# Graph layers of a small network: search tiles of layer 0 regrouped between the products, node gathers of 128 rows

## What was changed

The search runs one chunk ahead, in runs of 1, 9, 1 and 3 tiles: one between products 0 and 1, nine between products 1 and 2 (after the transposes of the next chunk's attributes), one between products 2 and 3, three after product 3. VectorE makes the comparison rows for the chunk after next before the third reduction instead of after all four, and the loads of them move along. ScalarE takes the signs in the same runs. The transposes for the relation carries move from behind chunk 3 into chunk 4, and those of the search result from before chunk 26 into chunk 27. The node stage's buffers get 128 partitions, and its gathers take 128 rows instead of 125 (the last three are not used).

```diff
--- before.py
+++ after.py
@@ -303,7 +303,8 @@
                     return got if f is None else got.rearrange("p (c f) -> p c f", f=f)
             raise AssertionError("no room")
 
-        nr = [dense(NPART, DG * GROUP_ROW, GROUP_ROW) for _ in range(4)]
+        nr_all = [dense(P, DG * GROUP_ROW, GROUP_ROW) for _ in range(4)]
+        nr = [ap[0:NPART, :, :] for ap in nr_all]
         hn = dense(NPART, DC * HID, HID)
         ht = dense(P, T4 * NPART)
         x1t = dense(P, T8 * NPART)
@@ -535,18 +536,17 @@
             load0(0)
             load0(1)
             load_all(2)
-            load_all(3)
             sp.wait_ge(no_group_made, 1)
             sp.dma_start(d_grp[EP:EP + P, :], no_group[:, :]).then_inc(no_group_stored, 16)
             sp.dma_start(d_a1[EP:EP + P, :], no_group[:, AT[1]:AT[1] + SLOTS[1]]).then_inc(no_group_stored, 16)
             for k in range(CHUNKS + 1):
                 if k + 2 < CHUNKS:
                     load0(k + 2)
-                if k + 4 < CHUNKS:
-                    load_all(k + 4)
+                if k + 3 < CHUNKS:
+                    load_all(k + 3)
                 if k:
                     store(L0, 0, k - 1)
-                if k == CHUNKS - 3:
+                if k == CHUNKS - 1:
                     sp.wait_ge(last_rows_ready, 1)
                     sp.dma_start(d_last_u, last_rows[:, :].rearrange("u (g m) -> u g m", g=TURNS)) \
                         .then_inc(last_stored, 16)
@@ -684,8 +684,8 @@
                 above(pool, D["z"], k - 3)
                 for c in range(DG):
                     pool.indirect_dma_start(
-                        out=nr[s][:, c, :], out_offset=None, in_=d_grp[:, :],
-                        in_offset=bass.IndirectOffsetOnAxis(ap=gidx[0:NPART, k * DG + c:k * DG + c + 1], axis=0),
+                        out=nr_all[s][:, c, :], out_offset=None, in_=d_grp[:, :],
+                        in_offset=bass.IndirectOffsetOnAxis(ap=gidx[:, k * DG + c:k * DG + c + 1], axis=0),
                     ).then_inc(D["in"][s], 16)
 
         @block.tensor
@@ -740,7 +740,6 @@
 
             carry_turns(0)
             carry_turns(1)
-            search(1, range(K))
 
             def group_carry_turns(n):
 
@@ -774,30 +773,40 @@
 
             def layer0(k):
                 pe.wait_ge(L0["turned_sb"], k + 1)
-                for g in range(GROUPS):
+
+                def product(g):
                     products(L0, k, g, turned[k % 2], w0).then_inc(L0["msg"], 1)
-                    if k + 2 < CHUNKS:
-                        search(k + 2, range(4 * g, 4 * g + group_tiles(g)))
-                    if g == 1 and k + 1 < CHUNKS:
-                        turn_chunk(L0, (k + 1) % 2, (k + 1) // 2)
-
-            pe.wait_ge(carried, 2)
-            turn_chunk(L0, 0, 0)
-            for k in range(CHUNKS - 2):
-                layer0(k)
-                if k == RELATIONS - 1:
-                    pe.wait_ge(L0["turned_sb"], k + 2)
+
+                def search_next(a, b):
+                    if k + 1 < CHUNKS:
+                        search(k + 1, range(a, b))
+
+                product(0)
+                search_next(0, 1)
+                product(1)
+                if k == RELATIONS:
                     pe.wait_ge(groups_marked, 2)
                     pe.transpose(ps_turn[:, 0:P], group_whole[:, :], ident[:, :]).then_inc(group_whole_turned, 1)
                     pe.wait_ge(carried, 3)
                     carry_turns(2)
                     carry_turns(3)
                     pe.wait_ge(carried, 4)
-            pe.wait_ge(last_ready, 1)
-            for g in range(TURNS):
-                mm = pe.transpose(ps_hist[0:TU, g * P:(g + 1) * P], last_f[:, g * TU:(g + 1) * TU], ident[:, :])
-            mm.then_inc(last_turned, 1)
-            for k in range(CHUNKS - 2, CHUNKS):
+                if k + 1 < CHUNKS:
+                    turn_chunk(L0, (k + 1) % 2, (k + 1) // 2)
+                else:
+                    pe.wait_ge(last_ready, 1)
+                    for g in range(TURNS):
+                        mm = pe.transpose(ps_hist[0:TU, g * P:(g + 1) * P], last_f[:, g * TU:(g + 1) * TU], ident[:, :])
+                    mm.then_inc(last_turned, 1)
+                search_next(1, 10)
+                product(2)
+                search_next(10, 11)
+                product(3)
+                search_next(11, K)
+
+            pe.wait_ge(carried, 2)
+            turn_chunk(L0, 0, 0)
+            for k in range(CHUNKS):
                 layer0(k)
             group_carry_turns(0)
 
@@ -958,7 +967,7 @@
                                bias=query[:, u:u + 1], scale=-1.0, accum_out=sign_sum[:, u:u + 1]) \
                     .then_inc(signed, 1)
 
-            for u in range(2 * K):
+            for u in range(K):
                 sign(u)
 
             act.wait_ge(weights_in, 16 * 33)
@@ -1001,29 +1010,27 @@
 
             def layer0(k):
                 j, i = k % 2, k // 2
-                tiles = range((k + 2) * K, (k + 3) * K) if k + 2 < CHUNKS else range(0)
+                tiles = range((k + 1) * K, (k + 2) * K) if k + 1 < CHUNKS else range(0)
                 if k + 1 < CHUNKS:
                     pad_chunk(k + 1)
-                for u in tiles[:8]:
+                for u in tiles[:1]:
                     sign(u)
                 if k + 1 < CHUNKS:
                     copy_turns(L0, k + 1, turned[(k + 1) % 2], 4 * k)
+                for u in tiles[1:10]:
+                    sign(u)
                 groups_go_on(L0, 0, j, i)
                 if k:
                     sums_out(L0, 0, k - 1)
-                for u in tiles[8:]:
+                for u in tiles[10:]:
                     sign(u)
 
             pad_chunk(0)
             copy_turns(L0, 0, turned[0], 0)
-            for k in range(CHUNKS - 2):
+            for k in range(CHUNKS):
                 layer0(k)
             act.wait_ge(last_turned, 1)
             act.activation(last_rows[:, :], ps_hist[0:TU, 0:TURNS * P], ACT.Copy).then_inc(last_rows_ready, 1)
-            for k in range(CHUNKS - 2, CHUNKS):
-                layer0(k)
-
-
             sums_out(L0, 0, CHUNKS - 1)
 
 
@@ -1420,7 +1427,7 @@
                                                  group_part[:, cols], 0.0, ALU.mult, ALU.add)
                 ins.then_inc(layer["scan"], 1)
 
-            def messages(layer, j, i, a, b, scale_of):
+            def messages(layer, j, i, a, b, scale_of, between=None):
 
                 k, parts = i * 2 + j, 4
 
@@ -1443,15 +1450,16 @@
                 scale(0)
                 for g in range(1, GROUPS):
                     scale(g)
+                    if between is not None and g == GROUPS - 1:
+                        between()
                     add(g - 1)
                 add(GROUPS - 1)
 
             def layer0(k):
                 j, i = k % 2, k // 2
                 dve.wait_ge(L0["got"][j], GOT * (i + 1))
-                messages(L0, j, i, FEAT, FEAT, lambda g, n: x_src[:, k * K + 4 * g:k * K + 4 * g + n, :])
-                if k + 3 < CHUNKS:
-                    above_rows(k + 3)
+                messages(L0, j, i, FEAT, FEAT, lambda g, n: x_src[:, k * K + 4 * g:k * K + 4 * g + n, :],
+                         (lambda: above_rows(k + 2)) if k + 2 < CHUNKS else None)
                 dve.wait_ge(L0["reduced"], 4 * k + 4)
                 group_sums(L0, 0, k, part_sum[j][:, :, :], FEAT, 3)
 
@@ -1476,7 +1484,6 @@
             dve.wait_ge(prep, group_row_made)
             dve.sem_inc(groups_marked, 1)
             dve.wait_ge(keep_made, 2)
-            above_rows(2)
             counted = {CHUNKS * n // 5: n - 1 for n in range(1, 5)}
             for k in range(CHUNKS):
                 if k == 2:
@@ -1493,7 +1500,7 @@
                         dve.wait_ge(prep, m)
                         m = step(dve.reciprocal(inv_rel[:, :], first_run[:, :]))
                         dve.wait_ge(prep, m)
-                if k == CHUNKS - 2:
+                if k == CHUNKS - 1:
                     dve.wait_ge(signed, T)
                     dve.wait_ge(above_used[0], HALF)
                     dve.wait_ge(above_used[1], HALF)
```

## The program it belongs to

```python
# layer 0
ew = (efeat @ W_e + b_e).reshape(E, in_f, out_f)
msg = jnp.einsum('ei,eio->eo', feat[src], ew)
summed = jax.ops.segment_sum(msg, dst, num_segments=N)
neigh = summed / jnp.maximum(cnt, 1.0)[:, None]
# layers 1 and 2: _rgcn_layer
out = x @ root + bias
x_src = x[src]
for r in range(W.shape[0]):
    mask = (edge_type == r).astype(x.dtype)
    s = jax.ops.segment_sum(x_src * mask[:, None], dst, num_segments=x.shape[0])
    cnt = jax.ops.segment_sum(mask, dst, num_segments=x.shape[0])
    out = out + (s / jnp.clip(cnt, 1.0)[:, None]) @ W[r]
# whole
x = _layernorm(x + neigh + bias)
x = _layernorm(x + rgcn(relu(rgcn(x))))
```

## Where the time went without the edit

| what | before |
|---|---|
| median of 3 runs | 2095.39 us (2092.11 to 2097.5) |
| profiled execution: its time, its span | 2090.01 us, 2088.2 us |
| VectorE busy | 1305.6 us (63%) |
| GpSimd busy | 1452.2 us (70%) |
| TensorE matmul busy | 1154.2 us (55%) |
| ScalarE busy | 872.7 us (42%) |
| mean granted TensorE clock | 0.706 of full speed |
| 209 to 365 us (in layer 0): TensorE / VectorE / ScalarE / GpSimd busy of 156 us | 113.9 / 126.3 / 105.8 / 117.3 us, clock 0.98 |
| 1880 to 1910 us (node stage): the same of 30 us | 21.9 / 20.7 / 8.7 / 23.3 us, clock 0.78 |

### Profiler output for the unedited kernel

The page is one execution under the profiler, slowest core; times in us unless marked ns, Lnnn a source line. Parts: engine busy times, 40 slices in busy tenths (PEclk is TensorE's granted clock), DMA queues, the critical chain, the costliest instruction groups (busy, mean ns, idle before and its releaser), DMA issues.

```text
span 2088.2 us, 17732 instructions
## 1 busy us (share of the span) xinstructions
PE 1154.2 (55%) x4882; PEld 726.7 (35%) x4882; DVE 1305.6 (63%) x2408; ACT 872.7 (42%) x1821; POOL 1452.2 (70%) x1394
## 2 busy tenths in 40 slices
PE   3747767676633554455445155455555431677776
PEld 1313333332313444444444122222222211555555
DVE  5787888878754666656666245555555552566675
ACT  3635767675612434443444244444444410232222
POOL 5777777777417777777776277777777747877770
PEclk9978999999965555555555566666666655788777
DMA  6333444444221344434443312122222123454441
GB/s 194 85 83 84 122 105 125 107 129 107 65 66 26 94 112 112 111 92 100 112 112 89 98 31 39 31 39 39 40 39 40 30 50 92 108 128 120 121 124 52
DMA packets 243233, 180.27 MB, mean 86 GB/s; under 512 B 145172, under 2 KB 221282, under 8 KB 243034
## 3 DMA queue, kind: packets, MB, share of 16 engines
q1 hardware_dynamic: 176786, 139.46, 22.7%
q0 software_dynamic: 63664, 39.59, 12.7%
q10 hardware_dynamic: 2696, 0.23, 0.1%
HBM read 80.38 MB, written 102.37 MB: 88 GB/s over the span
## 4 chain that ended last, share of the span: by engine, by line
POOL 42%; issue 17%; PE 14%; DVE 14%; ACT 9%; DMA 4%; DVEq 0%; SPq 0%; ACTq 0%; POOLq 0%
POOL got L604 19%; POOL scratch L604 19%; PE ps_m L767 5%; ACT sign_out L957 5%; POOL arena L686 4%; PE ps_m L894 3%; ACT rows L985 2%; PE ps_hist L717 2%; DVE arena L1256 2%; DVE scanned L1418 2%; DVE prod_both L1432 2%; DMA arena<-group_sums,gidx 1%; DVE part_sum L1439 1%; PE ps_hist L718 1%; ACT keep L976 1%
## 5 line engine op out<-in xcount | busy, mean ns | idle before, releaser
L604 POOL DMA_INDIRECT x_src<-in_x,src_i x392 | 403.2, 1028 | 144.6 <-issue 126.5
L604 POOL DMA_INDIRECT got<-group_sums,last_of_src x392 | 400.7, 1022 | 126.2 <-issue 124.3
L604 POOL DMA_INDIRECT scratch<-group_sums,last_of_src x392 | 391.4, 999 | 124.7 <-issue 124.1
L767 PE MATMUL ps_m<-w,turned 128*128 128x512 f32 (+1 forms) x616 | 368.0, 711 | 73.6 <-DVE prod_both L1432 50.8
L957 ACT ACTIVATE sign_out<-ps_hist,arena 128x392 f16<-128x392 f32 x392 | 226.7, 583 | 201.7 <-PE ps_hist L718 199.1
L686 POOL DMA_INDIRECT arena<-group_sums,gidx x200 | 249.0, 1245 | 67.0 <-issue 59.2
L1418 DVE TENSOR_TENSOR_SCAN scanned<-keep,group_part 128x240 f32<-128x240 bf16 (+1 forms) x448 | 259.0, 645 | 19.0 <-ACT rows L985 10.7
L812 PE MATMUL ps_turn<-ident,prod_both 128*128 128x128 f32 x224 | 60.9, 428 | 298.6 <-DVE prod_both L1583 298.6
L985 ACT ACTIVATE rows<-scanned 128x952 f32<-128x952 f32 (+2 forms) x84 | 190.6, 2269 | 33.3 <-DVE scanned L1418 33.3
L717 PE MATMUL ps_hist<-key_hi,arena 128*128 128x392 f16 x392 | 134.7, 344 | 98.1 <-ACT sign_out L957 54.0
L757 PE MATMUL ps_turn<-ident,padded 128*128 128x128 f32 x224 | 49.4, 360 | 251.0 <-DVE padded L1651 246.9
(11 more groups left out here) (222 smaller groups left out, 2186.2 us busy)
## 6 DMA issues: line engine op xcount, KB each, us to landing
group_sums<-rows SPq DMA_DIRECT2D x56, 896.0 KB
group_sums<-rows SPq DMA_DIRECT2D x56, 476.0 KB, 4.5
arena<-edge_src SPq DMA_DIRECT2D x28, 896.0 KB, 4.4
group_sums<-rows SPq DMA_DIRECT2D x28, 448.0 KB
x_src<-in_x,src_i POOLq DMA_INDIRECT x392
got<-group_sums,last_of_src POOLq DMA_INDIRECT x392
scratch<-group_sums,last_of_src POOLq DMA_INDIRECT x392
x_src<-in_x SPq DMA_DIRECT2D x20, 280.0 KB
```

What stands on the lines that cost most here:

```text
L604: pool.indirect_dma_start(out=to[:, t, :], out_offset=None, in_=table, in_offset=bass.IndirectOffsetOnAxis(ap=of[:, k * K + t:k * K + t + ...
L767: mm = pe.matmul(ps_msg[g % 2][:, cols * t:cols * (t + at_once)], turns[:, g * P:(g + 1) * P], w[:, t:t + at_once, :], start=True, stop=True)
```

## On the chip

The kernel now needs 2.8% less time.

The kernel takes 2036.81 us (median of 4 runs, 2031.97 to 2044.9) against 2095.36 us before (with a fourth run beside the three of the table above): a ratio of 0.9723, with a 95% interval of 0.9706 to 0.974. It is faster by 58.6 us. The profiled executions took 2090.0 us before and 2044.9 us after, so the profiles differ by 45 us where the timed medians differ by 58.6 us. Of that gap, 5.4 us is that the profiled execution before was quicker than its median, and 8.1 us that the one after was the slowest of its four.

A forecast was written before the change was run, and what follows sets the result against it. Layer 0 was taken to be bound by its chunk loop, not its gathers, and the node stage mostly by the loop through TensorE and ScalarE; 2095.4 - 27 (layer 0) - 12 (node stage) = 2056 us, range 2040 to 2078.

The forecast's parts named there:

- The reason given for layer 0: Layer 0's chunk loop: VectorE waits for products 2 and 3 behind four-tile search runs; regrouping halves the wait, to 15.4 us a chunk.
- 30 for the chunks: Layer 0: steady chunks go from 16.9 to 15.4 us, which over some 21 chunks gains 30 us.
- 2 for the shorter start: Layer 0's start: becomes shorter and gives 2 us more.
- 5 taken back at the end: Layer 0: chunk 26, which now carries a search, and denser sharing take 5 us back.
- The bound by the gathers: Layer 0: the loop can gain at most some 36 us before the gathers of x_src hold it.
- The node stage: Node gathers go from 1.20 to 0.95 us, 2.5 us less for ten; about 12 of the possible 50 us arrive.
- row length: Node gathers: row length is not why they are slower; carry writes of 68, 128 and 260 floats take 1.62 to 1.64 us.

## Looking back

### Why the prediction was wrong in size and right in direction

**The measured outcome and its main cause.** The kernel got 58.6 us faster. The largest part, more than half, comes from one reordering on VectorE in layer 0: the comparison rows, without which TensorE cannot begin a chunk's search, are made before the third reduction of a chunk and not after its fourth. With this alone in the kernel before, chunks took 15.2 us instead of 16.9 us and the kernel took 2062.5 us, 32.1 us less than before. Both parts of the change were faster alone: all of layer 0's change alone took 2049.3 us (-45.5 us), and the node gathers of 128 rows alone took 2075.5 us (-19.3 us).

**The reason given for layer 0 was wrong.** The prediction said that VectorE waits for products because search runs of four tiles stand in front of products 2 and 3, and that regrouping the runs into 1, 9, 1 and 3 tiles takes half of that wait away, 1.5 us a chunk. With the runs put back to 4, 4, 4 and 2 tiles in the kernel after, chunks took 15.2 us instead of 15.0 us and the kernel 2032.7 us: the regrouping is worth 0.2 us a chunk. The earlier comparison rows, to which the prediction gave nothing, are worth 1.7 us. A row of waits names the product that came last, not what held the product. That was TensorE standing at the first search tile of each chunk until VectorE had made its rows: 45.9 us of such waits in 209 to 620 us before, 11.9 us with the rows made early in the kernel before, 40.6 us with the rows made late in the kernel after. The chain of waits before shows it as a loop of 16.9 us with two reductions in it, from 418.91 to 420.63 us. Without these 1.7 us the loop would take 15.2 us, which is what was measured.

**Its size was off as well.** The prediction gave layer 0 27 us: 30 for the chunks, 2 for the shorter start, 5 taken back at the end. The terms are best read where the gathers hold nothing, in the kernel after with half of layer 0's gathers left out, where layer 0 ended 52.3 us earlier than before (559.3 against 611.6 us).

- The chunks: a plain one gained 1.9 us and not 1.5 us, but those that do other work besides gained 0.2 to 0.9 us. The twenty steps from chunk 4 to chunk 24 gave 31.6 us together, so the 30 us came out about right, by luck, as they came from another cause.
- The start gave 9.5 us and not 2 us. The first scan came at 71.4 us (71.3 us in the kernel after) instead of 80.9 us. It came at 71 to 72 us in every variant that searches one chunk ahead, and at 80.7 us with the early rows alone. With one chunk's signs less before layer 0, ScalarE copies the weights of the products at 40.64 us in the kernel after instead of 54.89 us, and the first products are ready before VectorE is. The next three chunks gave 4.2 us more.
- The step from chunk 3 to chunk 4 (the first chunk is chunk 0) was given nothing. It went from 28.9 to 23.9 us. It stayed at 28.6 us with the early rows alone, and was 21.1 us with the runs of 4 put back into the kernel after. Whether it is due to the moved relation carries or to the shorter lead of the search was not isolated.
- The last three chunks took nothing back; they gave 3.8 us. What took time back in the kernel with all of layer 0's change and none of the node stage's was the gathers: its last chunk took 22.8 us, against 15.2 us with half of the gathers left out, and layer 0 gained 44.3 us instead of 52.3 us.

**The bound by the gathers was right, and it bit.** The prediction said that the loop could gain some 36 us before the gathers of source features hold it. In the profile after, the last gather starts at 553.2 us and layer 0's carry write, which ends the layer, comes 30 us earlier than before. With half of the gathers left out it came 22.3 us earlier still. But the bound is not a fixed one. In the profile of the kernel with the same layer 0 and the old node gathers, the last gather started at 538.9 us and the carry write came at 567.3 us. This would explain why the profiled execution after, 2044.9 us, was the slowest of four (2031.97 to 2044.9 us). That the other timed runs scatter for this reason is argued from the two profiles; they have no traces.

**The node stage.** The prediction took the gathers of 128 rows to cost 0.95 us instead of 1.20 us, and they do. It took row length to be without effect, from the three carry writes; also right. It expected 12 us of the possible 50 us to arrive, since after the first chunk the loop through TensorE and ScalarE would be as long as the gathers. With the node gathers alone changed the stage was 17.9 us shorter and the kernel 19.3 us faster. The mechanism held and the term was mis-sized. Of the stage's 16.7 us in the profile after, 3.6 us lie before the first chunk's sum (17.8 us after the first gather's start before, 14.2 us after): ten gathers of 0.25 us less, and a landing that the prediction left out, at the median 2.8 us after the issue instead of 3.9 us. The next five chunks took 68.9 us instead of 77.4 us (1714.61 to 1783.50, 1746.61 to 1824.02), 8.5 us less. The remaining 14 took 15.5 us each instead of 15.8 us, another 4.6 us. So the prediction let the loop hold the gathers too early: between 1714 and 1741 us TensorE was busy for 9.2 of 27 us, and the first steps took 12.5 and 13.7 us, near the 12.5 us that ten gathers of 0.95 us with pauses of 0.30 us need.

**The sum.** 2095.4 - 27 - 12 gave 2056 us. With what the parts measured alone, 45.5 and 19.3 us, it would have been 2030.6 us; measured were 2036.8 us, within the uncertainty of the first of them (0.9766 to 0.9855, so 30 to 49 us).

### What to carry to other kernels

When an engine waits for another, follow the chain of waits round one whole period and list every piece of work in the loop; what does not feed the next link, here two reductions of 1.7 us ahead of the comparison rows, can move out. Here it was worth its full length in each period, 16.9 to 15.2 us. A producer that others wait for should be issued before work that nobody waits for. When a loop gets faster, look for the stream that ran beside it with slack: here the gathers took back 8 to 22 us. Try an indirect gather with a few rows more: padded from 125 to 128 rows it went from 1.20 to 0.95 us, while trimming it to 127 or 124 rows made it dearer.

### What the runs showed of the hardware

The time that GpSimd takes for an indirect gather of rows of 260 floats depends on the number of rows in steps that have little to do with its size: 0.87 us for 32 rows, 0.95 us for 128, but 1.20 us for 125, 1.28 us for 124 and 2.55 us for 127, and again 0.99 us for 120 and 126 (the shortest of 20 each; at the median 127 and 126 rows took 2.95 and 1.42 us). The Trainium skill, page "DMA: Bandwidth & Descriptors", section "Why a DMA increments its semaphore by 16 and not by 1", states that a transfer uses the largest number of engines up to 16 that divides the slowest dimension of both its sides, 127 partitions giving 1, with an exception for some direct copies issued by GpSimd.
The carry writes of 68, 128 and 260 floats a row took 1.62 to 1.64 us alike, and in the profile after the gathers of 128 rows of 16, 17, 32 and 260 floats had medians of 947, 947, 947 and 949 ns, so the row's length does not show in GpSimd's time.

The same stream of 392 gathers started last at 538.9 us and at 553.2 us in two executions of the same layer 0, at medians of 944 and 947 ns an instruction: a stretch that is held by such a stream varies by 14 us from run to run. The median hides the difference. The instructions took 390.5 and 399.0 us together, as 26 and 43 of them were longer than 1.2 us, and the stream's three pauses took 9.7 and 14.7 us. With the comparison rows late in the kernel after, 79 were longer than 1.2 us and the last gather started at 567.1 us; some twenty of these took about 2 us, most of them once a chunk. What makes them long stays open.
